# Attention kernel on one core: output made transposed, with whole fp32 probabilities scaled beforehand, and a deeper order of batches

## What was changed

Probabilities keep fp32. The exponential's own accumulator gives the row sums, VectorE multiplies the probabilities by the inverse sums before they are transposed, and the transposed probabilities are copied once, by VectorE for groups 0, 2 and 3 and by ScalarE for group 1. The values (128 x 64, fp32) are now the stationary operand; two heads' results lie in the lower and upper 64 partitions of one bank, so that the output comes out already transposed. The fp16 split, the remainder, the scaling of `on` and its transposition fall away. The row extreme with the null logit is a small operation of its own (`maxima`). `qT`, `kT`, `kvs` and `oT` exist twice, `pr` and `pT` once for each of four groups, most semaphores are split by group or half, and `step(n)` now covers the queries of n, the softmax of n - 1, the output of n - 2 and the final norm of n - 3. The loop has 19 steps (the first two partly filled ones stand ahead of it) where it had 17.

```diff
-        kvs = sb("kvs", [128, NH + 2 * D])
-        vaug = sb("vaug", [128, 2, D + 1], F16)
+        kvs = sb("kvs", [128, 2, NH + 2 * D])
...
-        qT = sb("qT", [128, PAIRS, T])
-        kT = sb("kT", [128, T])
+        qT = sb("qT", [128, 2, PAIRS, T])
+        kT = sb("kT", [128, 2, T])
+        nnt = sb("nnt", [128, NH])
         nnl = sb("nnl", [128, 2, NH])
         ssb = sb("ssb", [128, HGS, HG, T])
-        nm = sb("nm", [128, NH])
+        mx = sb("mx", [128, NH])
+        nm = sb("nm", [128, 2, NH])
         pnd = sb("pnd", [128, NH])
         pn = sb("pn", [128, 2, NH])
-        pr = sb("pr", [128, 2, HG, T])
-        pTh = sb("pTh", [128, 2, HG, T], F16)
-        pTl = sb("pTl", [128, 2, HG, T], F16)
-        den = sb("den", [128, HG])
+        pr = sb("pr", [128, HGS, HG, T])
+        pT = sb("pT", [128, HGS, HG * T])
+        rsum = sb("rsum", [128, 2, NH])
+        den = sb("den", [128, NH])
         rden = sb("rden", [128, 2, NH])
-        on = sb("on", [128, NH, D])
         an = sb("an", [128, NH])
-        oT = sb("oT", [128, PAIRS, T])
+        oT = sb("oT", [128, 2, PAIRS, T])
         anT = sb("anT", [NH, T])
...
             def probs_T(m, g):
                 if not live(m):
                     return
-                pe.wait_ge(c_exp, 4 * m + g + 1)
-                if later(m) or g >= 1:
-                    pe.wait_ge(e_pl, 4 * m + g)
+                pe.wait_ge(e_pn[g], m + 1)
+                if g >= 1:
+                    pe.wait_ge(c_pT[g - 1], m + 1)
+                elif later(m):
+                    pe.wait_ge(c_pT[3], m)
                 for i in range(HG):
-                    last = tr(PTB[:, i * T:(i + 1) * T], pr[:, g % 2, i, :], ident)
-                last.then_inc(t_pT, 1)
-            def values(m, g):
-                if not live(m):
-                    return
-                pe.wait_ge(e_pl, 4 * m + g + 1)
-                if g == 0:
-                    pe.wait_ge(g_v, 2 * m + 2)
-                if later(m) or g >= 1:
-                    pe.wait_ge(e_on, 4 * m + g)
-                for i in range(HG):
-                    o = OB[:, i * (D + 1):(i + 1) * (D + 1)]
-                    mm(o, pTh[:, g % 2, i, :], vaug[:, 0, :], start=True, stop=False)
-                    mm(o, pTh[:, g % 2, i, :], vaug[:, 1, :], start=False, stop=False)
-                    last = mm(o, pTl[:, g % 2, i, :], vaug[:, 0, :], start=False, stop=True)
-                last.then_inc(t_av, 1)
+                    last = tr(PTB[:, i * T:(i + 1) * T], pr[:, g, i, :], ident)
+                last.then_inc(t_pT[g], 1)
+            def values(m, half):
+                if not live(m):
+                    return
+                pe.wait_ge(c_pT[2 * half], m + 1)
+                pe.wait_ge(c_pT[2 * half + 1], m + 1)
+                if half == 1:
+                    pe.wait_ge(c_oT[0], m + 1)
+                elif later(m):
+                    pe.wait_ge(c_anT, m)
+                else:
+                    pe.wait_ge(one["a_xnT"], NG)
+                for w in range(0, HG * T, 256):
+                    for r in range(2):
+                        last = mm(XB[D * r:D * r + D, w:w + 256], kvs[:, m % 2, NH + D:], pT[:, 2 * half + r, w:w + 256],
+                                  start=True, stop=True)
+                last.then_inc(t_av[half], 1)
...
             def step(n):
-                p, x = n - 1, n + 1
-                outputs_T(p, 0)
-                queries(x, 0)
-                probs_T(n, 0)
-                values(p, 3)
-                queries(x, 1)
-                keys_values(x)
-                outputs_T(p, 1)
-                null_weights_T(p)
-                probs_T(n, 1)
-                values(n, 0)
-                if live(p):
-                    project(p)
-                else:
-                    null_value()
-                queries_T(x, 0)
-                keys_T(x)
-                probs_T(n, 2)
-                values(n, 1)
-                scores(x, 0)
-                queries_T(x, 1)
-                values(n, 2)
-                probs_T(n, 3)
-                scores(x, 1)
+                queries(n, 0)
+                probs_T(n - 2, 2)
+                values(n - 2, 0)
+                scores(n - 1, 1)
+                probs_T(n - 2, 3)
+                keys_values(n)
+                queries(n, 1)
+                values(n - 2, 1)
+                project(n - 3)
+                probs_T(n - 1, 0)
+                queries_T(n, 0)
+                null_weights_T(n - 2)
+                keys_T(n)
+                queries_T(n, 1)
+                scores(n, 0)
+                probs_T(n - 1, 1)
...
             def exps(m, g):
                 if not live(m):
                     return
-                act.wait_ge(e_s, 4 * m + g + 1)
-                if later(m) or g >= 2:
-                    act.wait_ge(t_pT, 4 * m + g - 1)
+                act.wait_ge(e_nm[g // 2], m + 1)
+                if later(m):
+                    act.wait_ge(t_pT[g], m)
                 for i in range(HG):
-                    last = fn(pr[:, g % 2, i, :], ssb[:, g, i, :], ACT.Exp, scale=-1.0,
-                              bias=nm[:, HG * g + i:HG * g + i + 1])
-                last.then_inc(c_exp, 1)
+                    h = HG * g + i
+                    last = fn(pr[:, g, i, :], ssb[:, g, i, :], ACT.Exp, scale=-1.0, bias=nm[:, m % 2, h:h + 1],
+                              accum_out=rsum[:, m % 2, h:h + 1])
+                last.then_inc(c_exp[g], 1)
...
             def step(n):
-                p, x = n - 1, n + 1
-                probs_T(p, 3)
-                exps(n, 0)
-                outputs_T(p, 0)
-                squared_queries(x, 0)
-                probs_T(n, 0)
-                null_probs(n, 0)
-                exps(n, 1)
-                squared_queries(x, 1)
-                keys_values(x)
-                outputs_T(p, 1)
-                null_weights_T(p)
-                norm_seeds(x)
-                probs_T(n, 1)
-                exps(n, 2)
-                null_probs(n, 1)
-                unit_keys(x)
-                queries_T(x, 0)
-                keys_T(x)
-                probs_T(n, 2)
-                output_seed(p)
-                exps(n, 3)
-                output(p)
-                queries_T(x, 1)
+                squared_queries(n, 0)
+                exps(n - 1, 0)
+                outputs_T(n - 2, 0)
+                null_probs(n - 1, 0)
+                exps(n - 1, 1)
+                squared_queries(n, 1)
+                keys_values(n)
+                outputs_T(n - 2, 1)
+                null_probs(n - 1, 1)
+                norm_seeds(n)
+                exps(n - 1, 2)
+                unit_keys(n)
+                queries_T(n, 0)
+                keys_T(n)
+                null_weights_T(n - 2)
+                output_seed(n - 3)
+                exps(n - 1, 3)
+                probs_T(n - 1, 1)
+                queries_T(n, 1)
+                output(n - 3)
...
             def biased_scores(m, g):
                 if not live(m):
                     return
-                dve.wait_ge(t_s, 4 * m + g + 1)
-                if g == 0:
-                    dve.wait_ge(e_nl, 2 * m + 2)
-                if later(m):
-                    dve.wait_ge(c_exp, 4 * m + g - 3)
-                    if g % 2 == 0:
-                        dve.wait_ge(g_pnd, 2 * m - 1 + g // 2)
+                dve.wait_ge(t_s[g], m + 1)
+                if later(m):
+                    dve.wait_ge(c_exp[g], m)
                 else:
                     dve.wait_ge(one["a_bias"], g + 1)
                 for i in range(HG):
                     h = HG * g + i
                     last = v.tensor_tensor_reduce(ssb[:, g, i, :], SB[g % 2][:, i * T:(i + 1) * T],
-                                                  bias[:, h, :], 1.0, nnl[:, 0, h:h + 1], ALU.add, ALU.min,
-                                                  nm[:, h:h + 1])
-                last.then_inc(e_s, 1)
-            def low_part(m, g):
-                if not live(m):
-                    return
-                dve.wait_ge(c_pT, 4 * m + g + 1)
-                v.tensor_tensor(pTl[:, g % 2].rearrange("p i t -> p (i t)"), PTB[:],
-                                pTh[:, g % 2].rearrange("p i t -> p (i t)"), ALU.subtract).then_inc(e_pl, 1)
-            o_g = OB[:, 0:HG * (D + 1)].rearrange("p (i d) -> p i d", d=D + 1)
+                                                  bias[:, h, :], 1.0, 3e38, ALU.add, ALU.min, mx[:, h:h + 1])
+                last.then_inc(e_s[g], 1)
+            def maxima(m, half):
+                if not live(m):
+                    return
+                hs = slice(8 * half, 8 * half + 8)
+                dve.wait_ge(e_s[2 * half], m + 1)
+                dve.wait_ge(e_s[2 * half + 1], m + 1)
+                dve.wait_ge(e_nl, 2 * m + 2)
+                v.tensor_tensor(nm[:, m % 2, hs], mx[:, hs], nnl[:, m % 2, hs], ALU.min).then_inc(e_nm[half], 1)
             def sums(m, g):
```

(205 more changed lines are left out.)

189 lines of the change are left out of this document (103 added, 86 removed).

## What the kernel has to compute

```python
xn = ln(x, g_norm)
q = (xn @ Wq).reshape(b, n, HEADS, DIM_HEAD).transpose(0, 2, 1, 3)
kv = xn @ Wkv                       # one k and one v (64 wide) for all heads
...                                 # a null key and value are put in front
q = l2norm(q) * q_scale
k = l2norm(k) * k_scale
sim = jnp.einsum('bhid,bjd->bhij', q, k) * SCALE + attn_bias   # causal mask
attn = softmax(sim, axis=-1)
out = jnp.einsum('bhij,bjd->bhid', attn, v)
out = out.transpose(0, 2, 1, 3).reshape(b, n, HEADS * DIM_HEAD)
return ln(out @ Wout, g_out)        # added to x
```

## The kernel as it stood

| what | value |
|---|---|
| median of three runs | 373.54 us (367.73 to 377.31) |
| the profiled execution | 371.61 us, its span 369.8 us |
| TensorE busy, weight loads beside it | 314.7 us (85%), 230.5 us (62%) |
| VectorE busy | 282.3 us (76%) |
| ScalarE busy | 223.3 us (60%) |
| GpSimd busy | 66.5 us (18%) |
| mean granted TensorE clock | 0.95 of full speed |
| chain that ended last | TensorE 49%, VectorE 20%, ScalarE 18%, issue 9% |

### Profiler output for the unedited kernel

The page is one execution under the profiler, slowest core; times in us unless marked ns, Lnnn a source line. Parts: engine busy times, 40 slices in busy tenths (PEclk is TensorE's granted clock), DMA queues, the critical chain, the costliest instruction groups (busy, mean ns, idle before and its releaser), DMA issues.

```text
span 369.8 us, 8075 instructions
## 1 busy us (share of the span) xinstructions
PE 314.7 (85%) x2653; PEld 230.5 (62%) x2653; DVE 282.3 (76%) x1176; ACT 223.3 (60%) x653; POOL 66.5 (18%) x223
## 2 busy tenths in 40 slices
PE   5978999999777989789897898988989898978861
PEld 4824645557345767577675676757677676757751
DVE  2696697979759789797797977969696886969640
ACT  2323312212757768787787877868687685868541
POOL 0040201112100121221222212221121212111122
PEclk9996999999999999999999999989898998989886
DMA  6904000000000000000000000000000000000000
GB/s 182 250 7 118 0 0 0 2 1 3 0 0 2 3 7 3 11 0 10 9 1 9 3 9 8 3 9 2 9 2 8 10 2 8 2 7 4 9 7 8
DMA packets 12545, 6.68 MB, mean 18 GB/s; under 512 B 3494, under 2 KB 12222, under 8 KB 12504
## 3 DMA queue, kind: packets, MB, share of 16 engines
q1 hardware_dynamic: 12504, 6.17, 6.4%
HBM read 5.10 MB, written 1.06 MB: 17 GB/s over the span
## 4 chain that ended last, share of the span: by engine, by line
PE 49%; DVE 20%; ACT 18%; issue 9%; DMA 1%; SPq 1%; POOL 0%; POOLq 0%; DVEq 0%; ACTq 0%
DVE ssb L1093 8%; PE bk L525 7%; PE bk L434 5%; PE bq L470 5%; PE bq L358 5%; ACT pTh L735 4%; ACT pr L719 4%; PE bk L337 4%; ACT q L741 4%; PE bk L503 4%; PE bk L446 3%; PE bk L340 3%; PE bq L484 3%; ACT qT L788 3%; PE bk L429 2%
## 5 line engine op out<-in xcount | busy, mean ns | idle before, releaser
L1093 DVE CUSTOM_DVE_ANT_0 ssb<-bk,bias,nnl 128x128 f32<-128x128 f32 x256 | 74.4, 345 | 15.7 <-PE bk L434 15.6
L719 ACT ACTIVATE pr<-ssb,nm 128x128 f32<-128x128 f32 x256 | 81.1, 393 | 0.0
L1103 DVE TENSOR_TENSOR pTl<-bk,pTh 128x512 f16<-128x512 f32 x64 | 43.8, 684 | 3.4 <-ACT pTh L735 3.2
L446 PE MATMUL bk<-const,pr 128*128 128x128 f32 x256 | 41.5, 287 | 0.9 <-ACT pr L719 0.9
L735 ACT ACTIVATE pTh<-bk 128x512 f16<-128x512 f32 x64 | 37.9, 592 | 2.9 <-PE bk L446 2.9
L756 ACT ACTIVATE oT<-bk 128x512 f32<-128x512 f32 x32 | 19.2, 601 | 32.6 <-PE bk L503 32.5
L434 PE MATMUL bk<-kT,qT 64*128 64x128 f32 x512 | 38.5, 292 | 0.0
L446 PEld LDWEIGHTS bk<-const,pr 128*128 128x128 f32 x256 | 29.8, 147 | 13.4 <-issue 10.8
L470 PE MATMUL bq<-wq,xT 128*128 128x512 f32 x64 | 37.9, 680 | 0.0
L434 PEld LDWEIGHTS bk<-kT,qT 64*128 64x128 f32 x512 | 32.1, 192 | 7.3 <-issue 7.3
L675 ACT ACTIVATE gs<-bk 128x512 f32<-128x512 f32 x20 | 11.8, 594 | 40.0 <-PE bk L337 40.0
(11 more groups left out here) (220 smaller groups left out, 646.7 us busy)
## 6 DMA issues: line engine op xcount, KB each, us to landing
xa<-in_x SPq DMA_DIRECT2D x4, 256.0 KB, 4.4
biasr<-relbias_scratch SPq DMA_DIRECT2D x4, 256.0 KB, 4.0
out<-ores SPq DMA_DIRECT2D x16, 64.0 KB, 1.6
wq<-in_L_cond_Wq SPq DMA_DIRECT2D x1, 512.0 KB, 4.2
wo<-in_L_cond_Wout SPq DMA_DIRECT2D x1, 512.0 KB, 5.2
rows<-in_p_rows SPq DMA_DIRECT2D x1, 304.0 KB, 5.6
wg<-in_L_cond_w_gate SPq DMA_DIRECT2D x1, 256.0 KB
wu<-in_L_cond_w_up SPq DMA_DIRECT2D x1, 256.0 KB
```

Of the source, the lines that this page charges most:

```text
L446: last = tr(PTB[:, i * T:(i + 1) * T], pr[:, g % 2, i, :], ident)
L719: last = fn(pr[:, g % 2, i, :], ssb[:, g, i, :], ACT.Exp, scale=-1.0, bias=nm[:, HG * g + i:HG * g + i + 1])
L1093: last = v.tensor_tensor_reduce(ssb[:, g, i, :], SB[g % 2][:, i * T:(i + 1) * T], bias[:, h, :], 1.0, nnl[:, 0, h:h + 1], ALU.add, ALU.min ...
L1103: v.tensor_tensor(pTl[:, g % 2].rearrange("p i t -> p (i t)"), PTB[:], pTh[:, g % 2].rearrange("p i t -> p (i t)"), ALU.subtract).then_inc ...
```

## A guess before measuring

No single engine was taken to bound the attention stage, but a closed round of waits over single buffers. From 95 us on, two filling steps 17 us, fourteen full ones 213 and three draining ones 29 gave 354 us, between 336 and 372.

## On the chip

Run time went down by 5.0%.

| what | before | after |
|---|---|---|
| median | 373.11 us (367.73 to 377.31) | 351.57 us (350.04 to 353.98) |
| span of the profiled execution | 369.8 us | 352.2 us |
| TensorE, VectorE, ScalarE busy | 314.7, 282.3, 223.3 us | 309.6, 289.3, 224.6 us |
| mean granted TensorE clock | 0.95 | 0.945 |

The ratio is 0.950, with a 95% interval of 0.936 to 0.965. Ratios compare the fast executions of both kernels, while the medians also take in slower ones at a lower clock, so that medians differ by more than a ratio says. The kernel is 21.5 us faster by the medians and about 18 us by the ratio. Its engines did nearly the same work; VectorE even did more.

A forecast was written before the change was run, and what follows sets the result against it.

The forecast's parts named there:

- more room: Attention steps at a lowered clock: more gain expected there than in full steps, which go from 15.8 to 15.2 us; no size given.
- A step is a closed round of waits; opening it lets the busiest engine set the step.: Attention step: engines wait in turn over single buffers; doubled buffers and new order let the busiest engine set it.
- VectorE stays near 14.3 us, full steps take 15.2 us.: Attention step: VectorE's savings and added work nearly cancel, about 14.3 us; full steps go from an average 15.8 to 15.2 us.
- The level to start from: VectorE's busy time before the change, read from one 17 us stretch at full clock: 14.7 us.
- The scalings: VectorE, probabilities: sixteen added scalings at 227 ns, some 160 ns remaining each where they overlap, 2.6 us a step.
- Two filling steps in 17 us, three draining ones in 29.: Ends of the attention pipeline, counted from 95 us on: two filling steps 17 us, three draining steps 29 us.
- The value matmuls cost 2.2 us a step if the column halves overlap, 4.0 if not.: TensorE: eight added fp32 matmuls of 256 columns, about 2.2 us overlapped or 4.0 in turn; TensorE ends near 13.4 or 15.2.
- the way to the other side: TensorE: value matmuls do not overlap, clock at half for longer; two extra filling steps, steps of 16.8 us, 376 us.
- ScalarE's reads of the accumulator: ScalarE, attention step: added reads of the accumulator cost perhaps 1.6 to 3 us, against 1.8 us saved by three dropped copies.

## Review

### Why the prediction was right in its total, and wrong in what makes it up

The forecast was 354 us, between 336 and 372; measured were 351.6 us. Its total is right, but two of its terms are off by much more than that, in opposite ways, and the largest single cause of the gain isn't in it.

**The main cause is a VectorE operation made shorter by a constant, and the TensorE clock that it and the new order keep up.** The operation that adds the bias and takes the extreme runs 256 times. It took 345 ns while its extreme started from a column in SBUF and takes 282 ns with a constant. With this one constant put into the kernel before, and nothing else, the ratio was 0.955 (353.4 us), where the whole change has 0.950 (351.6 us). Half of these 4.5% is the shorter operation itself. The kernel before with only TensorE's wait filled, and the operation still at 345 ns, had ratio 0.978 (364.2 us), and the changed kernel with the constant taken out had 0.970 (363.0 us) instead of 0.950; by both comparisons the shorter operation is worth 7 to 9 us (11 us between the medians). The other half is the clock.

**The rest of the change isn't nothing.** Without the constant it still had ratio 0.970: it took the step from 15.29 to 14.52 us and kept the clock at 1.00 in the full steps. The parts don't add (4.5% and 3.0% alone, 5.0% together), since either of them wins back the same lowered clock. The intervals of the two ratios, 0.939 to 0.970 and 0.961 to 0.979, overlap, so that the constant is the larger part is likely and not certain.

**The clock.** The prediction saw the granted clock at 0.90 in a later step and expected "more room" there, without a number. In the kernel before, TensorE idled 1.45 us in each step, waiting for those same VectorE operations, and in five of the thirteen full steps, all behind 242 us, its clock then fell to 1.2 GHz for up to 3.4 us; such a step took 16.6 to 16.9 us instead of 15.29. The other eight had the same wait and kept the clock; why is not shown. Four matmuls that nobody reads, put into that wait, kept the clock at 1.00 in all thirteen and brought about 8 us by the ratio (9.6 us by the medians). The constant alone cut the wait to 1.0 us and kept the clock up as well; so did the new order. This is why a saving of 1.0 us of VectorE a batch, or 0.5 us a step, moved the whole by about 17 us. The Trainium skill, page "TensorE: Matmul & The Clock Gate", section "A second HAM failure mode: psum-queue depth-cycling", tells of short idle times between groups of matmuls that make the clock go back and forth; this trace agrees, with a longest idle time of 1.46 us in the full steps.

**"A step is a closed round of waits; opening it lets the busiest engine set the step."** Right. VectorE was busy 39.1 of 46.0 us over three steps before and 40.35 of 41.45 after; the two waits of 1.1 and 0.7 us a step are gone. With the same operations in an order of the old depth the step was 14.51 us, with the new depth 13.82 us, at equal VectorE work. Against that one order the depth is worth 0.69 us a step; a better order at the old depth isn't excluded.

**"VectorE stays near 14.3 us, full steps take 15.2 us."** Wrong: 13.45 us and 13.82 us. The level to start from was too high: it fits a stretch of 17 us in the filling with VectorE busy 14.7, while over three full steps of the kernel before VectorE was busy 13.04 us a step. Left out was the shorter bias-and-extreme operation, sixteen times 0.06 us. The scalings cost more than forecast: 279 ns each and 0.19 us from one to the next (3.1 us a step against 2.6), since the row of 227 ns by which they were sized is of an addition of a constant. And on top of VectorE's work the prediction left 0.9 us of waits that the new order doesn't have; it took less than half of the gain that its own argument promised (15.8 to 15.2 us, where VectorE's own 14.3 us was to be the limit).

**"Two filling steps in 17 us, three draining ones in 29."** Wrong the other way. The queries of the third step start at 123.4 us, 28 us behind the 95 us at which the attention was taken to begin; the last full step ends near 317 us (303.4 + 13.8), and 35 us follow. In the filling TensorE had two waits of 3.7 us, and from 95 to 123.4 us its mean clock was 0.76. Together that is 17 us more than forecast, against 14 x 1.38 = 19 us less for the full steps. Two errors that cancel made the total come out right, which was luck.

**"The value matmuls cost 2.2 us a step if the column halves overlap, 4.0 if not."** Right: twice 1.08 us, and TensorE was busy 13.2 us a step (13.4 forecast). With both heads in one half they took 1.9 us for each eight, TensorE became the engine that sets the step, 15.01 us, and the kernel took 371.5 us in a single execution. That is one half of the way to the other side that the prediction named (it gave 376 us, with a lowered clock besides), and it was real; the clock stayed at 1.00 in those steps. The Trainium skill, page "TensorE: Matmul & The Clock Gate", section "Measured speedup vs the span model", has 2.38 times for three column tiles of 32; here two of 64 gave 1.91 / 1.08 = 1.8 times.

**ScalarE's reads of the accumulator** were put at 1.6 to 3 us a step. Each took 189 ns, and the exponentials start 0.39 us apart instead of 0.29, so 1.6 us; ScalarE was busy 12.2 us of a step of 13.82 and didn't set it.

On top of the constant, what the new way of making the output brought is little. Beside the kernel before with the constant (step 14.82 us, first output at 131.4 us, 353.4 us in all), the new way at the old depth had a step of 14.51 us but its first output at 141.9 us, and took 361.7 us; the depth brought it to 351.6 us. Why the filling of the new way is so much longer was read from the waits and the clock, and not tried by itself.

### What to carry to other kernels

Before a pipeline is rebuilt, look at the most frequent operation on the engine that others wait for, and at its smallest operands: a per-partition scalar that can be a constant was here worth 4.5% alone, where the rebuild and the constant together gave 5.0%. Look at the granted clock beside TensorE's waits; behind an idle stretch of 1.45 us the lowered clock cost another 1.3 to 1.6 us where it fell, and filling or shortening such a stretch is cheap to try. And count a deeper pipeline's filling and draining from where each engine really starts: 1.47 us a step for twelve steps was here almost paid back by a first output that came 17 us later, before a draining that was 11 us shorter.

### What the runs showed of the hardware

- A scalar read from SBUF made VectorE operations on 128x128 longer. The bias-and-extreme operation of 128x128 took 282 and 285 ns with a constant, 345 and 344 ns with the column, in both kernels; and a tensor-scalar operation on 128x128 took 228 ns with a constant, 279 ns with one column and 346 ns with two (the last with two arithmetic steps where the others have one, which was not tested apart). The two-column and the constant one, in the changed kernel, by form:

```profile
L882 DVE TENSOR_SCALAR ph<-ph,pstat 128x128 f32<-128x128 f32 x2 | 0.7, 346 | 0.1
...
L885 DVE TENSOR_SCALAR ph<-ph 128x128 f32<-128x128 f32 x2 | 0.5, 228 | 0.8 <-ACT ph L612 0.8
```

  The Trainium skill, page "ScalarE: Activation LUTs", section "What ACT_TABLE_LOAD costs", states for ScalarE that each such operand adds about 93 ns. These runs show 51 to 67 ns for VectorE and did not vary ScalarE's.
- TensorE's granted clock went to 1.2 GHz for up to 3.4 us at a time, in five of thirteen steps, in a kernel whose TensorE was busy 88.6 of 99.45 us there, with no idle time longer than 1.46 us. In two other kernels, with 1.0 us or 0.43 us as the wait at that place, it stayed at 2.4 GHz in all thirteen steps.
- Two fp32 matmuls of 256 columns with 64-wide stationary operands overlap in different column halves: 1.08 us for eight instructions, 1.91 us in one half.
